# The first B row of the first phase: spread by a K=1 matmul on TensorE in place of a DRAM broadcast and a ScalarE copy

### Which function is being tuned?

```python
h = _layernorm(x) * (1 + ca) + sa
proj = einsum('blh,ph->blp', h, in_proj_w);  u, gate = split(proj, 2)
u = silu(causal_conv(u, conv_w) + conv_b)
dt_r, Bm, Cm = split(einsum('bdl,pd->blp', u, x_proj_w), [128, 144])
dt = softplus(einsum('blr,dr->bld', dt_r, dt_proj_w) + dt_proj_b);  A = -exp(A_log)
def step(state, xs):                       # over the 2048 tokens
    state = exp(dt_t[:, :, None] * A) * state + (dt_t * u_t)[:, :, None] * B_t[:, None, :]
    return state, einsum('bdn,bn->bd', state, C_t)
y = (scan(step) + u * D) * silu(gate)
x = x + ga * einsum('bld,hd->blh', y, out_proj_w)
h = _layernorm(x) * (1 + cb) + sb
x = x + gb * moe(h)                        # softmax over the top 8 experts, plus the shared one
```

### What does the change do?

In the preparation of the first chunk TensorE multiplies, between the second and third dt projection, a row of ones (K=1) by row 0 of `bc_low` and so writes B's first row to all partitions of bank 5. It waits for the copy of `bc_low` first. The load of that row from DRAM and ScalarE's copy of it are gone; `b_loads` counts the arrivals of the first half's buffer as one fewer. All other B rows, and all C rows, go as before.

```diff
+        def b_loads(g, hf):
+
+            return g + hf
...
                 if p == 0:
                     sp.wait_ge(bc_written, 16)
-                    load_b(0, 0, 0)
...
             def copy_b(p, i, hf):
 
                 g = i + p * BODIES
-                sca.wait_ge(b_arrived[hf], (g + 1) * 16)
+                sca.wait_ge(b_arrived[hf], b_loads(g, hf) * 16)
...
                 def first_decay(i, c):
-                    if c % 2 == 0 and b_in_psum(p, i):
+                    if c % 2 == 0 and b_in_psum(p, i) and (p > 0 or i > 0 or c > 0):
                         copy_b(p, i, c // 2)
                     decay(p, i, c, 0)
...
                 elif r == 0:
-                    dve.wait_ge(b_arrived[hf], (g + 1) * 16)
+                    dve.wait_ge(b_arrived[hf], b_loads(g, hf) * 16)
...
                 for b in range(DB):
                     mm(piece_bank(KH + DB + 1 + b)[:], w_dt[:, b * P:(b + 1) * P], dt_low[:], start=True, stop=True) \
                         .then_inc(piece_ready, 1)
+                    if b == 1:
+                        pe.wait_ge(piece_read, KH + 2)
+                        pe.wait_ge(dve_setup_steps, 4)
+                        mm(b_bank(0)[:], ones[0:1, :], bc_low[0:1, :], start=True, stop=True).then_inc(b_ps_ready, 1)
```

### Where does the old version spend its time?

How to read it: one execution, slowest core, us unless ns; L and a number is a source line. 1 busy time by engine, 2 the same in 40 slices (tenths; PEclk the granted TensorE clock), 3 DMA queues, 4 the chain that set the end, 5 groups by cost and what they waited for, 6 DMA issues and landing times.

```text
span 1043.5 us, 9579 instructions
## 1 busy us (share of the span) xinstructions
PE 954.9 (92%) x2410; PEld 430.0 (41%) x2416; DVE 842.4 (81%) x1191; ACT 383.6 (37%) x618; POOL 614.1 (59%) x542
## 2 busy tenths in 40 slices
PE   7868976859989999969989999989999999999997
PEld 3323422524334445524334445534444464444443
DVE  5689998899999797999998897999999864444343
ACT  3536555324444444424444343444444211111111
POOL 2357766659778795658778794679999800000000
PEclk9979999979999999979999999999999999999999
DMA  4211212224434454225434453255555323333331
GB/s 168 74 40 62 81 63 71 101 96 155 131 138 142 143 171 137 96 91 171 141 135 145 137 168 120 93 172 185 167 181 168 123 79 130 128 128 127 132 126 51
DMA packets 84507, 129.57 MB, mean 124 GB/s; under 512 B 11740, under 2 KB 32860, under 8 KB 84324
## 3 DMA queue, kind: packets, MB, share of 16 engines
q1 hardware_dynamic: 84144, 128.41, 36.5%
q10 hardware_dynamic: 308, 0.54, 0.2%
HBM read 126.01 MB, written 2.90 MB: 124 GB/s over the span
## 4 chain that ended last, share of the span: by engine, by line
PE 71%; DVE 18%; issue 6%; ACT 3%; DMA 1%; POOL 1%; DVEq 0%; ACTq 0%; SPq 0%; POOLq 0%
PE bank L1344 19%; PE bank L1322 18%; PE bank L1333 18%; DVE states L972 6%; DVE d_bu L957 4%; PE bank L1384 3%; PE bank L1253 2%; PE bank L1361 2%; PE bank L1293 2%; DVE bank L930 1%; PE bank L1283 1%; PE bank L1219 1%; PE bank L1426 1%; DVE bank L989 1%; DVE act L980 1%
## 5 line engine op out<-in xcount | busy, mean ns | idle before, releaser
L489 POOL TENSOR_TENSOR prod<-states,c_repl 128x512 f32<-128x512 f32 x256 | 329.0, 1290 | 163.0 <-DVE states L972 142.0
L972 DVE TENSOR_TENSOR_SCAN states<-bank,carry,d_bu 128x512 f32<-128x512 f32 x248 | 314.2, 1278 | 5.8 <-ACT bank L625 3.0
L625 ACT ACTIVATE bank<-dt,a_neg 128x512 f32<-128x512 f32 x256 | 176.1, 690 | 271.5 <-DVE states L972 271.4
L1322 PE MATMUL bank<-h_moe,w_gu 128*128 128x512 f32 x512 | 247.1, 605 | 20.0 <-DVE inter L999 20.0
L1333 PE MATMUL bank<-h_moe,w_gu 128*128 128x512 f32 x512 | 246.3, 604 | 14.2 <-DVE bank L989 14.2
L498 POOL TENSOR_TENSOR y<-y,prod 128x512 f32<-128x512 f32 x192 | 246.2, 1283 | 21.8 <-issue 0.3
L1344 PE MATMUL bank<-inter,w_down 128*128 128x512 f32 (+1 forms) x528 | 250.7, 598 | 1.4 <-DVE inter L999 1.4
L641 ACT ACTIVATE act<-bank 128x512 f32<-128x512 f32 x132 | 78.5, 595 | 263.1 <-PE bank L1322 238.0
L1322 PEld LDWEIGHTS bank<-h_moe,w_gu 128*128 128x128 f32 x512 | 94.9, 192 | 150.0 <-issue 149.6
L1333 PEld LDWEIGHTS bank<-h_moe,w_gu 128*128 128x128 f32 x512 | 98.1, 193 | 140.4 <-issue 121.5
L1344 PEld LDWEIGHTS bank<-inter,w_down 128*128 128x128 f32 (+1 forms) x528 | 100.9, 192 | 125.9 <-issue 125.5
(11 more groups left out here) (143 smaller groups left out, 538.3 us busy)
## 6 DMA issues: line engine op xcount, KB each, us to landing
w_gu<-pair_w SPq DMA_DIRECT2D x132, 256.0 KB, 2.5
w_rep<-w_scratch SPq DMA_DIRECT2D x264, 128.0 KB, 2.9
w_down<-pair_w SPq DMA_DIRECT2D x132, 128.0 KB, 2.4
b_rep<-bc_scratch SPq DMA_DIRECT2D x64, 256.0 KB, 3.7
c_repl<-bc_scratch SPq DMA_DIRECT2D x64, 256.0 KB, 3.6
x_tok<-x_in SPq DMA_DIRECT2D x4, 512.0 KB, 3.2
out_dram<-x_mid SPq DMA_DIRECT2D x4, 512.0 KB, 2.8
w_in<-in_proj SPq DMA_DIRECT2D x1, 1024.0 KB, 5.3
```

The lines of the kernel that those rows point to most:

```text
L489: nc.gpsimd.tensor_tensor(prod[:, r, e, :], states[:, hf, d, :], c_repl[:, hf, :], ALU.mult).then_inc(prod_done[hf], 1)
L625: nc.scalar.activation(da_bank(p, i, c, e)[:], dt[p % 2][:, d, :], ACT.Exp, scale=a_neg[:, d, bass.ds(i * HALVES + c // 2, 1)]).then_inc(d ...
L972: v.tensor_tensor_scan(states[:, hf, d, :], da_bank(p, i, c, e)[:], d_input[:, e, :], carry[:, d, bass.ds(i * HALVES + hf, 1)], ALU.mult, ...
L1322: last = mm(gate_ps[q][:], w_gu[:, s, k * 2 * P:k * 2 * P + P], h_moe[:, k, :], start=(k == 0), stop=(k == KH - 1))
```

### How fast was the old version?

| | |
|---|---|
| time, median of 3 runs | 1042.23 us (1041.77 to 1047.16) |
| profiled execution: its own time, its span | 1045.34 us, 1043.5 us |
| busy share PE, DVE, POOL, ACT | 92%, 81%, 59%, 37% |
| first scan of the first phase starts | 45.33 us |
| granted TensorE clock 44 to 48 us, 48 to 52 us, 52 to 54 us | 1.00, 0.76, 0.50 |
| the same four matmul instructions (L1253) at 43.86 us, at 53.16 us | 1.88 us, 3.78 us |

### What did the forecast say?

Where the change acts, one thread (softplus, B row, exponential, first scan) was taken to bound the kernel. 1042.2 - 2.1 (thread) - 0.9 (clock) = 1039.2 us, taken as 1039.6 us for later waits; range 1036.8 to 1042.8 us.

### Did it help?

New time over old: 0.9969, so close to no change.

The changed kernel takes 1040.5 us (median of 20 runs, 1037.85 to 1042.96) against 1043.64 us before (20 runs, 1040.56 to 1047.16): a ratio of 0.9969 with a 95% interval of 0.9958 to 0.9981, 2.0 to 4.4 us less. The profiled execution after took 1039.99 us, its span 1038.1 us.

The account below looks back on a forecast made before the run.

Parts of the forecast that it names:

- ScalarE's wait of 2.43 us for the B row and its copy of 0.60 us: Ahead of the first exponential and first scan: the change takes ScalarE's 2.43 us DRAM wait and 0.60 us copy off the thread.
- The spread: Ahead of the third dt projection: one added matmul costs about 0.93 us, a quarter of 3.70 us for four projections.
- What the first scan gains reaches the end nearly whole: From the first scan on, one chain carries the 2.1 us nearly whole; 1039.6 us taken over 1039.2 us for later waits.
- The clock gives back half of the 1.9 us that it cost: At a first-phase gate projection of 3.78 us: low clock costs 1.9 us; a shorter TensorE wait perhaps returns 0.9 us.
- The slower way: TensorE's shifted gaps in the first phases bring two more low-clock stretches on the chain, 3.8 us: about 1043.9 us.

### Why was the prediction right, and which of its terms were off?

The main cause: ScalarE no longer waits for a DRAM load of the first B row ahead of the first exponential, so the first scan starts 1.63 us sooner; and TensorE, which waits for what the scan feeds, idles 0.72 us in place of 3.59 us there and keeps its clock. Holding ScalarE up by 1.67 us of copies that nobody reads in the changed kernel, without any load, took it to 1.002 of the time before (1.0007 to 1.0034), where the change had brought 0.9969. Putting the load back without ScalarE's wait left it at 0.9968. It is the delay and not the load.

- **The forecast** was 1039.6 us, from 1042.2 us, within 0.5% of the time before. Measured were 1040.5 us against 1043.64 us over more runs: 3.1 us less where 2.6 us was forecast. That the sum comes this close is in part luck: the gain at the first scan was put 0.5 us too high, and the gain from the clock, at the end of the first phase, 0.5 us too low.
- **ScalarE's wait of 2.43 us for the B row and its copy of 0.60 us leave the thread of work (softplus, B row, exponential) that sets the first scan.** Right: the table load now starts 0.18 us after the last softplus.
- **The spread, the new K=1 matmul that writes the B row to all partitions, costs the thread 0.93 us, so that 2.1 us are left.** Mis-sized: put between the second and third dt projection, it held the last two softplus up by 1.24 us (the last ended 5.30 us after the start of the `dt_low` copy before, 6.54 us after it now). With the 0.18 us, and 0.02 us that lay between copy and table load, that makes 2.43 + 0.60 + 0.02 - 1.24 - 0.18 = 1.63 us. The forecast took a quarter of four pipelined projections. The spread's weights were not loaded ahead: the trace after shows 0.76 us without a weight load before its own, and again before the next projection's, where between the first two projections it is 0.24 us.
- Taking the spread for a full projection was right: with a contraction of one row, its two matmul instructions took 587 and 692 ns; those of a product of 128 rows (the D term, u times D) took 592 ns (median). The Trainium skill has this in "TensorE: Matmul & The Clock Gate", section "Step-by-step: what each phase is for": throughput goes by the columns that are streamed, and the weight load by its columns, "row count K doesn't matter here". The trace agrees: 0.18 us for the weight load of one row, 0.19 us for 128.
- **What the first scan gains reaches the end nearly whole, less 0.4 us in later waits.** Right as far as the end of the first phase, the first residual add: with the spread moved behind the last projection the first scan came another 1.24 us sooner, and this add 1.2 us. That it reaches the end of the kernel is not shown by that run, whose ratio was 0.9963 (0.9947 to 0.998). Some 0.4 us were lost on the way: counted from the `dt_low` copy, the changed kernel's eleventh scan came 3.5 us sooner than before (35.37 us against 38.86 us), its seventeenth 3.1 us (46.79 us against 49.92 us). There the clock is low in both, and four sums of products took 3.78 us after and 3.51 us before. With the load put back and ScalarE not waiting, the seventeenth scan came at 46.44 us and nothing was lost.
- **The clock gives back half of the 1.9 us that it cost, 0.9 us.** Right in kind, too small. TensorE's idle time ahead of the first sums of products fell from 3.59 us to 0.72 us: 1.6 us because the products come sooner, 1.25 us because the late softplus push TensorE's work for the D term towards them. The second gate projection fell from 3.78 us to 1.98 us. By the eleventh scan that had brought 3.5 - 1.6 = 1.9 us, all of the cost and not half; with the 0.4 us lost behind it, the first phase won 3.0 - 1.6 = 1.4 us.
- That this idle gap is the reason is shown, for the first phase, by traces from both sides: with the gap filled by matmuls of zeros in the kernel before, the first phase ended 1.7 us sooner with the first scan 0.2 us sooner; with 3.37 us of gap opened in the changed kernel (its D term left out), it ended 1.0 us later with the first scan unmoved. In the times it is not shown: the ratios to before of 0.9985 (0.9966 to 1.0003) and 0.999 (0.9971 to 1.0009) reach no change against before and overlap the changed kernel's. The Trainium skill says in "TensorE: Matmul & The Clock Gate", section "What's actually happening", that "the default state is throttled, and activity releases the throttle". The trace of the kernel before agrees: the granted clock, 0.50 (1.2 GHz) between 54 and 56 us, was 1.00 (2.4 GHz) between 58 and 62 us, and TensorE was busy all that time.
- **The slower way, two more low stretches worth 3.8 us in later phases,** did not come. The part of the span behind the first residual add took 854.0 us after and 858.4 us before. It varies without a change: a second execution of the kernel before took 855.3 us here, and one execution with the load put back (a kernel whose median time was that of the changed kernel) 858.4 us. The stretches of low clock lie differently in these traces: between 206 and 246 us the granted clock was 0.87 in the changed kernel and 0.83 with the load put back.

What stays open: with ScalarE made to wait for the load and copy the row again, while the spread stayed, the first phase ended only 1.3 us later than in the changed kernel (1.1 us with TensorE's gap filled as well), yet the whole gain of 3.1 us was gone (ratios 1.001 and 1.0008). About two us of that are not found in the first phase. In the three shortest traces behind the first residual add (854 us) the first scan was early, and in all six with a late first scan that part took 855.3 to 858.7 us; but one with an early scan took 858.4 us. Whether a late first scan makes the later stretches of low clock more frequent, so that part of the gain lies there, or this is the spread of some twelve runs, was not settled.

### What carries over to other kernels?

A wait at the end of the thread that leads to the first use of a serial stage is worth its own length, less what takes its place (here 3.05 us less 1.42 us), and the idle time that it gives TensorE can cost about as much again in clock (here 1.4 to 1.9 us in the first phase): price both, and look at what TensorE does in the gap. A small matmul put into a pipelined row of others can cost more than its share of the row (here 1.24 us against 0.93 us); put it behind the ones that somebody waits for. Where executions of one kernel differ by several us, compare traces by stretches from a common event, not by their ends.

### What did the runs show of the hardware that was not expected?

- Around the first sums of the first phase the clock fell in four of the five executions in which TensorE had idled 2.38 us or more ahead of the first sums (2.38, 3.37, 3.59 and 4.14 us; not with 2.58 us), and in none of the five with 0.72 us or less. With 2.38 us it fell and with 2.58 us it did not, so the length of this gap alone does not decide.
- 1.67 us of copies that nobody reads on ScalarE cost the changed kernel 3.2 us by the end of the first phase.
- The time from the first residual add to the end was 853.9 to 858.7 us in ten traces of nine kernels that differ in the first phase alone, and 858.4 and 855.3 us in two executions of the kernel before: 3.1 us of play in one kernel, as much as this change is worth.
